# A four-layer graph kernel: the identity added by VectorE in the third layer, and three of four blocks split instead of two

## The diff under test

In the third layer three blocks of each tile are split instead of two. VectorE adds the identity in place to the four diagonal squares of the tile that holds them (tile `g` of group `g`), one step ahead of that tile, and TensorE and ScalarE wait for it; the four small matmuls, the copy and its buffer `tmp` go. The steps `hT` and `mx` of the tail (transposing the normalised values, and their product) move by one half tile of TensorE's order, `xn2` by one tile of ScalarE's.

```diff
--- before.py
+++ after.py
@@ -49,7 +49,7 @@
-        SPLIT = {L2: 2, L3: 4}
+        SPLIT = {L2: 3, L3: 4}
...
-        tmp = sb("tmp", [P, B, D])
...
         GCN_AT = {
-            "half": (1, 1), "gcn": (2, 2), "scaled": (3, 2), "keep_x": (4, 3), "norm": (4, 3), "hT": (8, 5), "h_t": (6, 4), "mx": (10, 7),
-            "xn2": (6, 5), "ss": (8, 6), "first": (9, 6), "ln": (10, 7), "second": (10, 7), "tanh": (11, 8), "third": (12, 8),
+            "half": (1, 1), "gcn": (2, 2), "scaled": (3, 2), "keep_x": (4, 3), "norm": (4, 3), "hT": (9, 5), "h_t": (6, 4), "mx": (11, 7),
+            "xn2": (7, 5), "ss": (8, 6), "first": (9, 6), "ln": (10, 7), "second": (10, 7), "tanh": (11, 8), "third": (12, 8),
...
-        self_ready = sem("self_ready")
+        self_added = sem("self_added")
...
                     tile_arrived(pe, p, g, k)
+                    if p == L2 and k == g:
+                        pe.wait_ge(self_added, g + 1)
                     for q in range(B - SPLIT[p]):
                         nc.tensor.matmul(acc[:, :], nat_b[:, k * B + q, :], ring[:, k % SLOTS, q, :], start=opens and q == 0, stop=False)
                     tail(2 * k + 1)
-                    if p == L2 and k == 2:
-
-                        pe.wait_ge(self_ready, g + 1)
-                        for b in range(B):
-                            nc.tensor.matmul(acc[:, b * P:(b + 1) * P], tmp[:, b, :], ident[:, :], start=False, stop=False)
...
                     tile_arrived(act, p, g, k)
+                    if p == L2 and k == g:
+                        act.wait_ge(self_added, g + 1)
...
-                    if p == L2 and k == 0:
-                        nc.scalar.activation(tmp[:, :, :], grp(nat_b, g), ACT.Copy).then_inc(self_ready, 1)
...
                 for k in range(TILES):
+                    if p == L2 and k == max(g - 1, 0):
+
+                        tile_arrived(dve, p, g, g)
+                        for b in range(B):
+                            eye = ring[:, g % SLOTS, b, b * P:(b + 1) * P]
+                            last = nc.vector.tensor_tensor(eye, eye, ident[:, :], ALU.add)
+                        last.then_inc(self_added, 1)
                     tail(k)
```

## The program it belongs to

```python
h = jnp.maximum(_layernorm(x), 0.0);  x = x + _L0_gnn_ref(h, adj, ...)   # adj @ h, then a GRU cell
h = jnp.maximum(_layernorm(x), 0.0);  x = x + _L1_gnn_ref(h, adj, ...)   # attention over adj.T
h = jnp.maximum(_layernorm(x), 0.0);  x = x + _L2_gnn_ref(h, adj, ...)   # the third layer, below
h = jnp.maximum(_layernorm(x), 0.0);  x = x + _L3_gnn_ref(h, adj, ...)   # hyperbolic layer, adj @ (...)

def _L2_gnn_ref(x, adj, weight):
    adj_hat = adj + jnp.eye(n)
    deg = jnp.sum(adj_hat, axis=1)
    d_inv_sqrt = (deg + 1e-08) ** (-0.5)
    support = d_inv_sqrt[:, None] * adj_hat * d_inv_sqrt[None, :]
    return jax.nn.relu((support @ x) @ weight)
```

## Where the time went without the edit

| | us |
|---|---|
| median of 3 runs (range) | 1245.48 (1240.59 to 1245.63) |
| profiled execution: its own time, its span | 1241.97, 1240.2 |
| busy over the span: TensorE, VectorE, ScalarE | 1179.3, 875.8, 774.9 |
| third layer, window 850 to 880: TensorE, VectorE, ScalarE busy | 30.00, 20.79, 17.62 |
| the same window: DMA share, rate | 0.84, 307 GB/s |
| first layer, highest rate in the page's slices | 355 GB/s |
| waits in 760 to 950: VectorE's split for TensorE (L464) | 51.9 |
| waits in 760 to 950: ScalarE's split for the tile's transfer | 69.0 |

### Its profile

The page is one execution under the profiler, slowest core; times in us unless marked ns, Lnnn a source line. Parts: engine busy times, 40 slices in busy tenths (PEclk is TensorE's granted clock), DMA queues, the critical chain, the costliest instruction groups (busy, mean ns, idle before and its releaser), DMA issues.

```text
span 1240.2 us, 19203 instructions
## 1 busy us (share of the span) xinstructions
PE 1179.3 (95%) x5452; PEld 712.7 (57%) x5452; DVE 875.8 (71%) x1686; ACT 774.9 (62%) x1668; POOL 459.9 (37%) x397
## 2 busy tenths in 40 slices
PE   5999999999999899999999999999998899999995
PEld 4777777777777333333333346666665556565653
DVE  5665656656656899888899845667766677777774
ACT  5866676667666655766656344556655667676763
POOL 4644445434445456555656731222222200000000
PEclk9999999999999999999999999999999899999998
DMA  9999999999999667667676658888888577777771
GB/s 323 316 355 340 347 335 351 345 353 347 339 352 339 225 201 241 223 210 237 210 229 216 224 203 305 294 306 304 305 293 290 177 248 261 261 254 265 258 268 51
DMA packets 115557, 341.06 MB, mean 275 GB/s; under 512 B 7728, under 2 KB 17200, under 8 KB 99120
## 3 DMA queue, kind: packets, MB, share of 16 engines
q1 hardware_dynamic: 108672, 337.67, 79.1%
q10 hardware_dynamic: 6832, 2.76, 0.8%
HBM read 271.19 MB, written 69.21 MB: 274 GB/s over the span
## 4 chain that ended last, share of the span: by engine, by line
PE 39%; issue 22%; ACT 1%; POOL 1%; DVE 1%; POOLq 1%; DMA 0%; DVEq 0%; ACTq 0%
PE acc_ps L482 17%; PE t_ps L435 8%; PE t_ps L490 5%; PE t_ps L459 2%; PE t_ps L460 2%; PE t_ps L464 2%; PE e L322 1%; PE t_ps L441 1%; PE e L383 1%; POOLq L1161 0%; ACT split_hi_t L706 0%; PE e L390 0%; DMA ring<-kept 0%; POOL sc L1194 0%; ACT junk L623 0%
## 5 line engine op out<-in xcount | busy, mean ns | idle before, releaser
L1041 DVE TENSOR_TENSOR split_lo_t<-ring,split_hi_t 128x1024 fp32r<-128x1024 f32 (+1 forms) x128 | 229.6, 1796 | 122.5 <-PE t_ps L464 95.0
L1092 DVE TENSOR_TENSOR t_lo<-t_ps,t_hi 128x512 fp32r<-128x512 f32 x256 | 171.9, 687 | 144.3 <-ACT t_hi L778 144.0
L706 ACT ACTIVATE split_hi_t<-ring 128x1024 fp32r<-128x1024 f32 (+1 forms) x128 | 190.1, 1486 | 126.7 <-DMA ring<-kept 126.4
L482 PE MATMUL acc_ps<-att_p,nat_a 128*128 128x512 f32 x512 | 239.2, 605 | 2.7 <-POOL att_p L1250 1.6
L1217 POOL TENSOR_TENSOR t_out<-t_hi,t_lo 128x512 f32<-128x512 f32 x128 | 166.8, 1305 | 198.3 <-DVE t_lo L1092 190.7
L1250 POOL TENSOR_TENSOR att_p<-att_w,ring 128x512 f32<-128x512 f32 x128 | 163.1, 1290 | 120.7 <-PE acc_ps L482 54.5
L482 PEld LDWEIGHTS acc_ps<-att_p,nat_a 128*128 128x128 f32 x512 | 91.2, 189 | 143.4 <-issue 111.1
L778 ACT ACTIVATE t_hi<-t_ps 128x512 fp32r<-128x512 f32 x256 | 149.1, 601 | 36.2 <-PE t_ps L519 33.7
L1083 DVE SCALAR_TENSOR_TENSOR att_w<-t_ps,exp_ms,ring 128x512 f32<-128x512 f32 x252 | 171.7, 739 | 0.0
L519 PE MATMUL t_ps<-ident,ring 128*128 128x128 f32 x1024 | 156.9, 278 | 7.8 <-DMA ring<-in_adj_dram 7.8
L519 PEld LDWEIGHTS t_ps<-ident,ring 128*128 128x128 f32 x1024 | 130.8, 144 | 43.7 <-issue 8.8
(11 more groups left out here) (175 smaller groups left out, 1704.7 us busy)
## 6 DMA issues: line engine op xcount, KB each, us to landing
ring<-in_adj_dram SPq DMA_DIRECT2D x128, 1024.0 KB, 6.2
ring<-kept SPq DMA_DIRECT2D x128, 1024.0 KB, 4.8
kept<-t_out SPq DMA_DIRECT2D x128, 512.0 KB, 8.0
x_all<-in_x_dram SPq DMA_DIRECT2D x8, 256.0 KB, 8.8
out_dram<-x_new ACTq DMA_DIRECT2D x8, 256.0 KB, 5.3
w_nat<-in_L_gnn_W_ih_dram ACTq DMA_DIRECT2D x1, 192.0 KB, 4.5
w_nat<-in_L_gnn_W_hh_dram ACTq DMA_DIRECT2D x1, 192.0 KB, 6.3
w_nat<-in_L_gnn_W_msg_dram ACTq DMA_DIRECT2D x1, 64.0 KB, 2.7
```

The source lines that it names most:

```text
L482: nc.tensor.matmul(acc_ps[:, :], nat_a[:, jb, :], att_p[:, jb % PBUFS, :], start=jb == 0, stop=jb == BLOCKS - 1).then_inc(att_mm, 1)
L706: nc.scalar.activation(split_hi_t[:, k % 4, 0:SPLIT[p], :], ring[:, k % SLOTS, B - SPLIT[p]:B, :], ACT.Copy).then_inc(split_hi, 1)
L1041: nc.vector.tensor_tensor(split_lo_slot(p, k), ring[:, k % SLOTS, B - SPLIT[p]:B, :], split_hi_t[:, k % 4, 0:SPLIT[p], :].bitcast(F32), AL ...
L1092: nc.vector.tensor_tensor(t_lo[:, jb % LAG, :], t_ps[jb % LAG][:, :], t_hi[:, jb % LAG, :].bitcast(F32), ALU.subtract).then_inc(lo_ready, 1)
```

## Forecast, written ahead of the run

TensorE was taken to set layer three's pace, with VectorE giving way first once TensorE's work shrinks. A saving of 18 us less about 8 us of new waits gave 1235.5 us, range 1227 to 1246 us.

## On the chip

Slower: a run takes 0.98% more time than it did.

The changed kernel takes 1254.79 us (median of 5 runs, 1253.1 to 1258.5), the kernel before 1241.94 us in the same comparison (median of 5 runs, 1240.3 to 1245.6). The ratio is 1.0098, with a 95% interval of 1.0076 to 1.0121: slower by about 1%. Less work for TensorE, and a longer kernel.

A forecast was written before the change was run, and what follows sets the result against it.

The forecast's parts named there:

- TensorE's saving: Layer three, TensorE: 0.17 us less per tile, 11 us in all, and about 7 us of identity matmuls; 18 us together.
- VectorE gives way first: Layer three: VectorE's gapless stretch grows from 16.4 to about 20.0 us, while TensorE has about 18.2 us.
- strongest way to a slower kernel: Layer three: VectorE's addition, held until the diagonal tile arrives, meets bunched work; groups wait over 3 us, about 1252 us.
- the main sum: Whole kernel: 18 us saved on TensorE less about 8 us of new waits; four additions of about 0.2 us each.
- 1 to 2 us of waits per group, 0.5 to 1.3 us of gain: Layer three: TensorE waits 1 to 2 us in most groups, leaving 0.5 to 1.3 us of gain per group.
- The rate of the transfers: Layer three: transfers go from about 300 to 320 GB/s, below the 350 GB/s of the first stage.
- ScalarE took its longer splits: Layer three: ScalarE waits for transfers for 69 of 190 us and takes 0.4 us more per tile easily.

## Looking back

### Why the prediction was wrong

The prediction was 1235.5 us with a range of 1227 to 1246 us and a chance of 0.10 for slower; the kernel takes 1254.8 us. Slower was the outcome, outside the range. The 1235.5 us were reckoned from 1245.5 us for the kernel before, which has a median of 1241.9 us here; counted from that, the miss is larger and not smaller.

**The main cause.** In the third layer VectorE works its instructions in a fixed order, and from the split of a group's tile 0 (the low part of the first of its eight 512 x 512 tiles) to that of its tile 4 it has no free time, as the remaining steps for the finished groups (the tail) lie between these splits. This run took 16.4 us before. TensorE needs its end, the low part of tile 4, about 18 us after the start. In the changed kernel the run takes 20.0 to 23.0 us in groups 2 to 6, and each of these groups lasts its run and 7.9 to 8.5 us: 27.8 to 31.0 us, where 25.7 us was possible. Splitting a third block and adding the identity both lengthen the run, the addition most where it has to wait for a transfer, and TensorE waits at its end. The stage, from the end of its first tile to the end of the fourth layer's first, shows both parts. "Ahead of the tail" and "behind the split" are the two places that the addition had in VectorE's order for a tile; the changed kernel has the first:

| third layer, us | identity by TensorE | added ahead of the tail | added behind the split |
|---|---|---|---|
| two blocks split | 223.2 (before) | 229.7 | 216.3 |
| three blocks split | 224.0 | 234.1 (changed) | 231.9 |

With two blocks split and the addition behind the split, the kernel took 1236.4 us against 1242.4 us. A third block on top costs 15.6 us of the stage (231.9 against 216.3) although TensorE's own work falls by 10 us; VectorE's run in groups 2 to 7 is 16.2 to 17.8 us there with two blocks and 19.2 to 22.0 us with three. The place of the addition costs 13.4 us with two blocks (229.7 against 216.3) and 2.1 us with three, where the run is too long in either place. All four kernels with VectorE's addition also have the changed order of the transposes; the two of the left column have the old one. A step of VectorE's tail, about 1.5 us, moved out of the run of the changed kernel took 2.0 to 3.7 us from tile 4 in groups 3 to 7, as it must if the run sets that tile; the kernel as a whole took 1275.9 us, since GpSimd and ScalarE then waited for that step.

**TensorE's saving was right.** The prediction had TensorE save 0.17 us per tile and about 0.9 us of identity matmuls per group; the tile went from 3.10 to 2.94 us, and group 1 became 2.2 us shorter, near the 2.3 us that had been reckoned for a group in which nothing else gives way. The split of 1536 columns takes 1.76 us undisturbed (estimate 1.8 us), the four additions 0.90 us (estimate 0.8 us).

**VectorE gives way first: right mechanism, wrong size.** The run was put at 20.0 us with one addition, against 18.2 us that TensorE leaves. With one addition in it, it took 21.9 to 23.0 us (groups 2 to 5). Two terms of it were missing. The first is the wait for the next diagonal tile, 0.7 to 2.9 us in these groups. The prediction's strongest way to a slower kernel named exactly this wait, with about 1252 us, and slower was given a chance of only 0.10: the main sum priced the addition at its busy time alone. Three transfers in the chain of waits of the changed kernel take 4.7 to 4.8 us each, and the addition asks for its tile a whole step ahead of its use. The second is a collision: as the run grew, the split of tile 4 came to lie beside GpSimd's two-input instruction and took 2.83 to 2.85 us instead of 1.76 us in groups 4 to 7; in group 3 it was a short step ahead of the split, 1.40 us instead of 0.43 us. Before the change the same instruction of GpSimd met the split of tile 5, which took 1.6 to 2.1 us instead of 1.2 us, and TensorE did not wait. So even without any addition in it the run of group 6 is 20.0 us (902.66 to 922.62 us), where 16.4 + 5 x 0.53 = 19.1 us was due.

**"1 to 2 us of waits per group, 0.5 to 1.3 us of gain": this step failed.** The sum set about 8 us of new waits in all against 18 us saved. TensorE's waits in the stage (727 to 953 us) are 22.9 us, by the view of who waits for whom:

```profile
PE e L321 <- DVE h_new L812: 10.3, 5, 3.2
PE t_ps L460 <- DVE split_lo_t L1044: 5.1, 7, 1.1
PE t_ps L455 <- ACT split_hi_t L704: 4.1, 2, 3.1
PE e L382 <- DVE agg_t L875: 3.4, 1, 3.4
```

Before, the same view has one wait of 0.6 us. The step was too low on its own terms too: 2.3 us of saving less 1 to 2 us of waits is 0.3 to 1.3 us, and eight groups of 1 to 2 us are 8 to 16 us, of which the sum took the low end. Where no addition lies in the run (group 6), tile 4 takes 5.50 us instead of 3.38 us, 2.1 us of wait, and the group lasts 27.83 us, hardly better than 27.93 us before. With three blocks and the identity still on TensorE that group lasts 27.82 us, as VectorE's run is 19.9 us in it too: once VectorE sets the length, taking 0.9 us of matmuls from TensorE gives nothing. With the addition in the run the groups 3 to 5 last 30.2 to 30.3 us, about 2.4 us more than that (0.9 us of work, 0.7 to 1.6 us of wait for the tile, and what follows).

**The two single events were left out.** In group 2 the addition stands ahead of the step that makes the sum of the finished group, which TensorE's next product needs: tile 1 takes 8.9 us instead of 4.0 us. And in group 0 the longer splits of ScalarE, VectorE and GpSimd stand in a chain ahead of the last source rows, and TensorE then waits 3.06 us for ScalarE's split of tile 4, where it waited 0.59 us before. A wait of 3.0 to 3.1 us is there in every kernel with three blocks split and in none with two. Tile 4 takes 7.7 us instead of 4.2 us, and the first tile ends 2.1 us later, 1.4 us of it for the longer splits and 0.7 us because the layer ahead ended later.

**The clock, not thought of.** Windows of the changed kernel around the wait in group 2, where the first number after GpSimd's is the granted clock:

```profile
785.00:790.00 5.00, 1.69 (x8) 1.03 (x6) 3.48 (x19) 2.82 (x4) 0.00 (x0) 0.96 0.92 342
790.00:795.00 5.00, 4.95 (x18) 3.92 (x19) 4.74 (x8) 2.13 (x3) 0.00 (x0) 0.70 0.17 69
795.00:800.00 5.00, 5.00 (x20) 3.44 (x19) 4.43 (x18) 2.01 (x2) 2.83 (x3) 1.00 0.69 231
```

TensorE was busy for only 1.69 us of the first window, and the granted clock then falls to 0.70 as the mean of 5 us, a mixture of the levels 1.2 and 2.4 GHz. The eight small matmuls behind the wait take 2.05 us instead of 1.05 us. The same happened behind the waits in group 0 (granted clock 0.57 from 745 to 749 us) and in group 5 (0.57 from 892 to 896 us). So some of the long waits are paid for a second time: in group 0 tile 4 takes 7.7 us, where with three blocks split and nothing else the same wait of 3.06 us kept the granted clock at 1.00 and tile 4 took 6.6 us. By the tile times it is 1.1, about 1.6 and 0.6 us in the three groups, 3.3 us in all, an estimate.

**What was right beside it.** The rate of the transfers was no limit (279 GB/s against 355 GB/s in the first layer), though the time of a single one reached TensorE by way of VectorE's addition, and ScalarE took its longer splits without setting the pace in groups 1 to 7.

What stays open. With three blocks alone the fourth layer took 2.1 us longer in the profiled run, and why was not tried. The later place of the transposes, which is part of the change, was not tried alone either. With two blocks and the addition behind the split it cost nothing (groups of 27.04 us, 0.89 us less than before). With the changed kernel's transposes yet another half tile later the kernel took 1264.5 us, so with a full VectorE their place is not free. In group 6 the changed kernel lasts as long with the later place as the one with three blocks alone with the old place (27.83 and 27.82 us).

### What to carry to other kernels

When work moves from a full engine to one that is about 70% busy, look at the longest stretch in which the receiving engine has no gap, and compare it with what the giving engine needs at its end; the mean share hides it. Price an instruction in an ordered queue at its wait plus its work, and put one that needs a transfer behind the work that others wait for: here that place alone turned a loss of 0.3% into a gain of 0.5%. And try the two halves of a change apart: the addition by VectorE alone, in the better place, took 1236.4 us, while both together took 1254.8 us.

### What was not expected of the hardware

- A two-input instruction of VectorE on 1536 columns took 2.85 us instead of 1.76 us beside one of GpSimd of 1.47 us; a short one (L812, 512 columns) took 1.40 us instead of 0.43 us in group 3, beside GpSimd's instruction of 1.26 us that had begun before it. In group 4 it began 0.11 us ahead of GpSimd's and kept its 0.43 us, and GpSimd's took 1.46 us: in both cases the one that began first kept its time.
- Some waits of TensorE of about 3 us were followed by a stretch at the lower clock: 0.57 of full speed from 892 to 896 us after a wait of 2.84 us, and 0.57 from 865 to 869 us after one of 3.34 us with the transposes a half tile later. The three low-part passes then take 1.26 and 1.65 us instead of 0.85 us. Others were not: after a wait of 3.22 us in group 3 of the changed kernel, and after 3.06 us with three blocks split and nothing else, the granted clock stayed at 1.00.
